# Leaving out sixteen warming matmuls of the front and the ten of the tail

### What is the reference?

```python
x = layernorm(x + linear_attention(x, W_q, W_k, W_v, W_o))      # phi = elu + 1, causal, head of 64
# then a block of its own, per batch of 256 tokens x 128 features:
q_in = rope(x)                                                  # 16 heads of 8
scores = q @ k.T * scale, masked causally; attn = softmax(scores)
x1 = layer_norm(x + (attn @ v) @ out_proj_w.T + out_proj_b, ln1_w, ln1_b)
gates = softmax(x1 @ gate_w.T + gate_b); top 2 of 8 experts
moe = sum over the two of gate * (x1 @ expert_w[e].T + expert_b[e])
y = layer_norm(x1 + moe, ln2_w, ln2_b)
x = layernorm(x + y)
```

### Which lines change?

Five calls are left out of TensorE's order; all else, the helpers among it, stays as it was. TensorE issues 26 matmuls fewer, each with 512 columns of bf16. The first of each group waited for a semaphore that was set before; the work behind has its own waits.

```diff
@@ -763,17 +763,14 @@
             lin_output(0)
             lin_keys(1)
             lin_scores(1)
-            first_warm(9)
             value_bias_turned()
             inputs(0)
-            first_warm(2)
             queries_keys(0)
             lin_values(1)
             lin_output(1)
             values(0)
             value_bias_out()
             inputs(1)
-            first_warm(5)
             queries_keys(1)
             a_unit(0, 0, 0)
             a_unit(0, 0, 1)
@@ -936,9 +933,7 @@
             output(3)
             experts(2, 2)
             experts(2, 3)
-            keep_warm(6)
             x1_turned(3)
-            keep_warm(4)
             logits(3)
             experts(3, 0)
             experts(3, 1)
```

### What did one profiled run look like?

How to read it: one execution, slowest core, us unless ns; L and a number is a source line. 1 busy time by engine, 2 the same in 40 slices (tenths; PEclk the granted TensorE clock), 3 DMA queues, 4 the chain that set the end, 5 groups by cost and what they waited for, 6 DMA issues and landing times.

```text
span 152.0 us, 2867 instructions; the slowest of 8 cores (148.8 to 152.0 us)
## 1 busy us (share of the span) xinstructions
PE 119.2 (78%) x970; PEld 95.3 (63%) x970; DVE 106.5 (70%) x318; ACT 64.0 (42%) x148; POOL 87.5 (58%) x113
## 2 busy tenths in 40 slices
PE   5519793797359999969999799999999995799000
PEld 1116461474348789857889679887988793869000
DVE  4100798847997899647858856768688578858981
ACT  3005610234501038643676465662878825244011
POOL 7999019355992029562546822538569887636252
PEclk9999999699955799999999999999999999599855
DMA  3894000005123100330005100000000000100102
GB/s 95 180 283 155 6 0 0 4 12 162 39 66 89 49 5 8 99 114 6 2 9 152 57 0 4 4 2 9 0 4 0 0 4 2 34 2 4 34 0 69
DMA packets 5504, 6.72 MB, mean 44 GB/s; under 512 B 369, under 2 KB 4721, under 8 KB 5362
## 3 DMA queue, kind: packets, MB, share of 16 engines
q1 hardware_dynamic: 5490, 6.54, 15.4%
HBM read 2.74 MB, written 0.52 MB: 21 GB/s over the span
## 4 chain that ended last, share of the span: by engine, by line
PE 49%; DVE 21%; DMA 13%; POOL 5%; issue 5%; ACT 2%; SPq 1%; POOLq 1%; DVEq 0%
DMA qk_st<-hl 7%; DVE xh L1267 6%; DMA x_in<-x 6%; PE bank L751 5%; PE bank L609 4%; PE bank L675 4%; PE bank L651 4%; PE bank L658 3%; PE bank L604 3%; DVE x_in L1429 3%; POOL rs L1739 3%; PE bank L601 2%; PE bank L567 2%; PE bank L749 2%; PE bank L613 2%
## 5 line engine op out<-in xcount | busy, mean ns | idle before, releaser
L1328 DVE TENSOR_REDUCE mx<-bank 128x2 f32<-128x512 f32 (+1 forms) x48 | 31.4, 680 | 6.9 <-PE bank L613 4.0
L1021 ACT ACTIVATE shared<-bank 128x512 f32<-128x512 f32 x48 | 27.7, 597 | 17.2 <-PE bank L651 9.3
L1755 POOL TENSOR_SCALAR_AFFINE_SELECT shared<-shared 128x1024 f32<-128x1024 f32 x16 | 17.5, 1092 | 16.3 <-ACT shared L1021 16.2
L1738 POOL TENSOR_SCALAR ve<-mv 128x2 f32<-128x2 f32 x16 | 3.5, 217 | 31.4 <-DVE mv L1256 31.4
L751 PE MATMUL bank<-w_hl,x_hl 128*128 128x256 f32 x96 | 16.9, 295 | 0.0
L609 PE MATMUL bank<-qk_st 126*128 126x256 f32 x64 | 15.9, 343 | 0.0
L751 PEld LDWEIGHTS bank<-w_hl,x_hl 128*128 128x128 f32 x96 | 14.8, 205 | 0.0
L651 PE MATMUL bank<-qk_st 128*128 128x256 f32 x64 | 14.5, 316 | 0.0
L604 PE MATMUL bank<-qk_st 126*128 126x128 f32 x64 | 13.2, 332 | 0.0
L1267 DVE TENSOR_SCALAR xh<-u_lin,mv,rs 128x128 f32<-128x128 f32 x8 | 11.8, 2639 | 1.6 <-POOL rs L1739 1.6
L601 PE MATMUL bank<-above_b,ident_b 128*128 128x512 bf16 x16 | 6.6, 413 | 7.3 <-DMA qk_st<-hl 5.5
(11 more groups left out here) (148 smaller groups left out, 266.4 us busy)
## 6 DMA issues: line engine op xcount, KB each, us to landing
qk_st<-hl SPq DMA_DIRECT2D x12, 256.0 KB
pack<-params SPq DMA_DIRECT2D x1, 1228.0 KB, 12.1
pack<-params SPq DMA_DIRECT2D x1, 770.0 KB, 13.4
x_in<-x SPq DMA_DIRECT2D x2, 256.0 KB, 6.2
out<-u_lin SPq DMA_DIRECT2D x4, 128.0 KB, 1.9
qk_st<-m_hl SPq DMA_DIRECT2D x16, 8.0 KB
pack<-params SPq DMA_DIRECT2D x1, 160.0 KB, 3.0
shared<-expert_b SPq DMA_DIRECT2D x1, 4.0 KB
```

Source lines behind the costliest of these rows:

```text
L1021: run(dst, src, ACT.Exp, scale=SCALE)._wait_ge(b_ready.sem, b_ready.at(s, slot + 1)).then_inc(b_used.sem, 1)
L1328: vec.tensor_reduce(dst, query_bank(b, slot)[:, :].rearrange("p (g x) -> p g x", g=heads), AX.X, ALU.max)._wait_ge(a_ready.sem, a_ready.at ...
L1755: gp.affine_select(out=blocks, in_=blocks, compare_op=ALU.is_ge, fill=0.0, base=0, pattern=[[0, 2 * G], [1, P]], channel_multiplier=-1)._w ...
```

### What were the times without the change?

| | before |
|---|---|
| time, median of 3 (lowest, highest) | 152.65 us (152.52, 154.35) |
| profiled execution: its own time | 153.6 us |
| profiled execution: span of the slowest core | 152.0 us |
| spans of the cores | 148.8 to 152.0 us |
| mean granted clock of the cores | 0.902 to 0.937 |
| TensorE busy (share of the span) | 119.2 us (78%) |
| VectorE busy | 106.5 us (70%) |
| ScalarE, GpSimd busy | 64.0 us (42%), 87.5 us (58%) |
| first_warm matmuls of core 6: start, length | 21.73, 2.12 us; 28.46, 1.06 us; 35.12, 1.24 us |
| keep_warm matmuls of core 6: start, length | 133.44, 1.47 us; 134.96, 1.03 us |

### What was predicted before the run?

It took TensorE to be short of clock, not of time, at two places, front and tail. Front +0.7, five nothing, freed place -0.2, experts +0.1 and slowest core +0.3 summed to +0.9 us: 153.5 us, range 152.0 to 155.2.

### Did it help?

Change in run time: +1.8%.

| | before | after |
|---|---|---|
| time, median (lowest, highest) | 153.29 us (152.52, 154.35), 4 runs | 156.12 us (155.64, 164.4), 4 runs |
| ratio after to before, 95% interval | | 1.0175 (1.0096 to 1.0255) |
| profiled execution: its own time | 153.6 us | 155.64 us |
| span of its slowest core | 152.0 us (core 6) | 154.1 us (core 0) |
| mean granted clock of the cores | 0.902 to 0.937 | 0.858 to 0.895 |

The account below looks back on a forecast made before the run.

Parts of the forecast that it names:

- the front term of +0.7 us: Front: without the two matmuls at 28.5 us the clock comes back later, +1.4 us or nothing at one half: +0.7.
- did not prevent: Front: the nine matmuls at 21.7 us did not prevent the clock of 0.50 from 27.5 until about 30.8 us.
- the two at 28.5 us: Front: they kept TensorE busy in the low stretch; without them, one half that the clock returns behind pair 1's output projection.
- the 1.8 forecast: Front: the output projection of pair 1, 1.10 us at full clock, would take 1.8 us with the clock late.
- two pieces of the chain: Front: the pieces before pair 1's output projection, 0.59 and 0.54 us, would take another 0.7 us together.
- The five at 35.1 us: Front: these matmuls stand ahead of work that waits for a DMA anyway, so leaving them out changes nothing.
- -0.2 for the freed place: Tail: six of ten stood ahead of x1_turned(3) for 1.47 us; ScalarE's 0.39 us idle is the most given back.
- +0.1 for the experts: Tail: batch 3's experts probably at half clock, 1.5 to 2.5 us more of TensorE, mostly hidden behind VectorE.
- The slowest core: +0.3: Tail: cores whose clock falls at other moments will see more, and the slowest one counts: +0.3 us.

### Why was the prediction wrong?

The forecast was 153.5 us in a range of 152.0 to 155.2; the kernel took 156.12. The direction and the place (the clock of the front, then the projections of pair 1 on the path) were right. Of the 2.6 us between the two, 0.6 is the kernel before, counted from a median of 152.65 us over three executions and 153.29 over four: its scatter, and no step of the reasoning. The rest is the change, 0.9 us in the forecast and 2.8 measured.

The front's sixteen warming matmuls are nine ahead of the first transposes of batch 0, two behind them and five further on; the front piece is the time from those transposes to the start of VectorE's 7 us layer-norm piece for batch 2.

- **Main cause.** The sixteen warming matmuls of the front kept TensorE's low clock short around its wait for batch 0's layer norm and rotary product. Left out alone, the front's sixteen took the kernel from 153.36 to 155.79 us in the median (ratio 1.0083, 1.0027 to 1.0138, where the whole change has 1.0175); the tail's ten alone left it at 153.33. After the whole change the front piece goes from 9.4 to 11.1 us in the mean, and to 11.64 on five of eight cores. All that comes after is shifted by it, since the middle did not take it back (90.3 and 90.1 us). With 22 warming matmuls in place of the nine, and nothing else changed, the clock was full and the front piece 8.2 us on all eight cores: it is the clock that acts. The tail's share is smaller (0.3 us on the slowest core when its ten alone are left out, 0.7 on the mean core), and about one microsecond of the whole, beyond what the two make one at a time, has no run that explains it.
- **The step that failed: the front term of +0.7 us, which wrote off the nine because they "did not prevent" the fall of the clock.** It was true that the clock fell in spite of them, and wrong that they could therefore be left out of the sum. They set how late it fell: with only the two out it fell behind the first transposes on all eight cores and was back before the output projection of pair 1 on six; with both groups out it fell ahead of the transposes on all eight and was back in time on three. The loss was then hung on the two at 28.5 us alone, at one half. With only the nine out the front piece took 10.0 us in the mean, with only the two out 10.0 as well, and with both out 11.1 to 11.5; the mean span of the eight cores, over four to six executions of each, grew by 0.6, 0.2 and 1.9 us. The prediction priced one group as nothing and the other as a coin toss; what was removed was a pair of which each stands in for the other.
- **The size of the front term** was 1.4 us at a chance of one half, so +0.7. The front piece grew by 1.7 us in the mean of the cores, and the late clock came in full on five of eight. In full it is 2.3 us between the slowest cores: the output projection went from 1.13 to 2.05 us, near the 1.8 forecast, but the matmuls ahead of it, from the query and key projections of batch 0 on, added 1.2 us where 0.7 was written for two pieces of the chain. Even at a chance of one, 1.4 us would have been too little.
- **The five at 35.1 us: nothing.** Right. With the nine and the two out and the five in place, the front piece was as in the full change, and they stand behind the work that was late. They were not left out alone.
- **The tail: -0.2 for the freed place, +0.1 for the experts.** It held for the time of the kernel with the tail's ten alone left out (ratio 1.0016, 0.9971 to 1.0060). The experts did run at 0.84 instead of 0.51 us, and VectorE hid most of it, but not all: with the tail's ten alone left out the mean tail grew by 0.5 us (24.2 for 23.7). A core whose clock had fallen ahead of the six warming matmuls lost nothing by their removal, as those ran slowly themselves: the slowest core after the change, whose clock fell at 130.6 us, had a tail of 25.2 us, and the cores of other kernels on which the six took 2.6 to 2.8 us instead of 1.5 had 25.4 to 25.6.
- **The slowest core: +0.3.** The slowest core grew by 2.1 us and the mean of the cores by 1.8, so the size is met; but the term was written for the tail, which brings 0.1 of this 0.3, so that the number is luck. After the change the slowest core has the long front piece and a low clock from about 131 us, where logits and experts run: a tail of 25.2 us against a mean of 24.0, where before it was 24.7 against 23.7.

The Trainium skill says, on its page "TensorE: Matmul & The Clock Gate", section "What's actually happening", that the clock has two states, a slow one as default and after idle time, and a full one after busy time. The traces agree: the granted clock is 0.50 or 1.00 in each stretch, and mixes only in windows that span a turn. The same section says that the monitor's window is free-running and does not start anew with the kernel, so that the turning point varies. The cores agree that it varies: in the profiled execution before, the clock fell behind the nine warming matmuls at about 25 to 29 us on seven cores; on the eighth it had been low earlier, from 17.6 to 24.4 us, and then stayed full until 38, and the front piece of that core took 8.2 us where the others took 9.2 to 10.3.

### What carries over to other kernels?

Warming matmuls can't be judged one group at a time: a group that does not keep the clock up still moves the moment at which it falls, and two groups can each be left out without a loss of time that can be told (ratios 1.0024 and 0.9973), while both together cost 1% (1.0098). Look at all cores, not at the slowest, since where the clock turns differs between them and the time is the maximum. A warming matmul ahead of work on the path is paid double on just those cores whose clock is low already (2.76 for 1.47 us here), which speaks for putting it into idle time that has a known end. One profiled execution is a thin sample of where the clock turns: the same front took 9.4 us in one and 8.8 in another.

### What was not expected of the hardware?

- The cost of a late clock came in steps, not spread evenly: the front piece was 11.63 or 11.64 us on 5, 7 and 5 cores of three kernels without the nine and the two, and 10.1 to 10.4 us on the others. (With only the two left out one core had 11.2.)
- TensorE at full occupancy did not bring the clock back at once: on core 0 after the change it was busy for all of 29.4 to 35.1 us and stayed at 0.50 throughout; full clock came back at 42.0 us.
- A front piece 1.2 us shorter in the mean (9.43 to 8.18, with 22 warming matmuls for nine) moved the kernel's time by nothing that could be measured. In the profiled execution a low clock in the tail of one core took it back; over all executions the cause is not shown.
